# Matmuls without a reader ahead of the first score products and in the first post chain of a decoder layer

### Which function is being tuned?

```python
def reference(x, ctx_4096, ...):
    x = _layernorm(x + _L0_attn_ref(x, ln_w, ln_b, Wq, Wk, Wv, Wo), axis=-1)
    x = _layernorm(x + _L0_xattn_ref(x, ctx_4096, ...), axis=-1)   # matmul(fake_quant(x), fake_quant(ctx))
    x = _layernorm(x + _L0_ffn_ref(x, ...), axis=-1)               # (silu(x @ Wg) * (x @ Wu)) @ Wd
    return x
```

### What was edited?

A new step, "warm", is put into the plan ahead of nine steps, after all else has been ordered. In it TensorE waits until the output projection's weights are there and until the one bank act_bank has been emptied by its last reader, and then issues a number of bf16 matmuls of 128x128 by 128x512 into act_bank. Nothing reads the products; no other engine takes part. There are 20 ahead of the first "max", 6 ahead of ("max", (0, 1, 0)), 10 ahead of the first "st", and 6 each ahead of attn_T, attn_proj, ln_T, ctx_mm and x2_T of the first sequence and ahead of ("ffn", (0, 0)).

```diff
+WARM_LEAD = (20, 6, 10)
+WARM_POST = (6, 6, 6, 6, 6, 6)
...
-    return split_units(plan)
+    warm = dict(zip([("max", (0, 0, 0)), ("max", (0, 1, 0)), ("st", (0, 0))] +
+                    [(kind, 0) for kind in ("attn_T", "attn_proj", "ln_T", "ctx_mm", "x2_T")] + [("ffn", (0, 0))],
+                    WARM_LEAD + WARM_POST))
+    out = []
+    for step in split_units(plan):
+        if warm.get(step):
+            out += [("warm", warm[step])]
+        out += [step]
+    return out
...
+            def keep_busy(count):
+
+                pe.wait_ge(w_ready, 2)
+                if aring.n >= 1:
+                    pe.wait_ge(abank_done, aring.n)
+                for _ in range(count):
+                    pe.matmul(act_bank[:, :], ident16[:, :], wo_q[:, 0, :], start=True, stop=True)
+
             for kind, i in plan:
+                if kind == "warm":
+                    keep_busy(i)
```

### What does the profiler show before the change?

One profiled execution on the slowest core, in us unless ns is written; L12 is line 12 of the kernel. 1 busy time (PEld: TensorE's weight loads), 2 busy tenths in 40 slices (PEclk: granted clock), 3 DMA queues, 4 the chain that ended last, 5 costly groups with the idle time before them and its releaser, 6 DMA issues.

```text
span 327.7 us, 4185 instructions
## 1 busy us (share of the span) xinstructions
PE 218.4 (67%) x1366; PEld 122.8 (37%) x1366; DVE 206.6 (63%) x476; ACT 172.1 (53%) x286; POOL 107.0 (33%) x114
## 2 busy tenths in 40 slices
PE   0013564046766675676693846999888859999992
PEld 0013453011222222222232224666566314888740
DVE  1899779479498888888867764544336572533233
ACT  1589645842389794976527353877643502233200
POOL 1159899180044442433011121244421220222200
PEclk9999999555599999999876676999979989999998
DMA  7950658999100000000000000000000000000001
GB/s 211 404 223 0 227 197 86 97 145 88 9 3 2 0 1 3 0 3 1 3 0 1 0 0 4 0 3 0 2 0 2 0 1 32 34 2 0 2 25 40
DMA packets 10933, 15.16 MB, mean 46 GB/s; under 512 B 1440, under 2 KB 8512, under 8 KB 10400
## 3 DMA queue, kind: packets, MB, share of 16 engines
q1 hardware_dynamic: 10912, 14.89, 21.0%
HBM read 12.20 MB, written 2.62 MB: 45 GB/s over the span
## 4 chain that ended last, share of the span: by engine, by line
PE 45%; DVE 29%; DMA 8%; issue 7%; ACT 6%; POOL 2%; SPq 2%; DVEq 0%; ACTq 0%; POOLq 0%
PE dve_bank L716 18%; PE dve_bank L739 4%; DMA qk_stack<-qk_scratch 4%; DVE mrow L1208 4%; DVE region_a L1229 4%; PE pv_bank L739 3%; PE pv_bank L652 3%; DVE mhalf L1215 3%; PE dve_bank L594 3%; DVE stats L1028 2%; DMA qk_stack<-maxT 2%; PE st_bank L624 2%; DMA ident<-cst 2%; DVE nibbles L1053 2%; PE dve_bank L548 2%
## 5 line engine op out<-in xcount | busy, mean ns | idle before, releaser
L716 PE MATMUL dve_bank<-tern,w_gu 128*128 128x256 f16 (+1 forms) x528 | 62.0, 279 | 0.4 <-DVEq L1311 0.4
L1208 DVE TENSOR_REDUCE mrow<-dve_bank 128x2 f32<-128x512 f32 x64 | 43.0, 688 | 22.5 <-PE dve_bank L594 20.5
L716 PEld LDWEIGHTS dve_bank<-tern,w_gu 128*128 128x128 f16 (+1 forms) x528 | 53.3, 103 | 10.3 <-DVEq L1311 1.4
L950 POOL TENSOR_TENSOR w_gu<-region_a,w_gu 128x512 f16<-128x512 f32 (+1 forms) x24 | 26.6, 1108 | 59.6 <-ACT w_gu L784 59.6
L594 PE MATMUL dve_bank<-qk_stack 128*128 128x256 f16 x128 | 29.0, 327 | 23.1 <-DMA qk_stack<-qk_scratch 8.8
L877 ACT ACTIVATE probs<-st_bank 128x1024 f32<-128x1024 f32 x32 | 32.6, 1019 | 20.6 <-PE st_bank L638 20.6
L962 POOL TENSOR_TENSOR rstd<-mv,small 128x1 f32<-128x1 f32 x16 | 9.3, 579 | 80.8 <-DVE mv L1031 80.3
L1229 DVE TENSOR_TENSOR region_a<-nib,st_bank 128x512 f32<-128x512 bf16 (+2 forms) x35 | 22.5, 643 | 12.3 <-ACT nib L857 11.1
L1307 DVE SCALAR_TENSOR_TENSOR trig<-trig,dve_bank 128x256 f32<-128x256 f32 (+1 forms) x22 | 9.3, 421 | 31.6 <-ACT trig L922 31.4
L522 PE MATMUL act_bank<-ident,tmp 128*128 128x128 bf16 x48 | 5.9, 261 | 34.8 <-DVE tmp L1122 24.8
L857 ACT ACTIVATE nib<-st_bank 128x512 bf16<-128x512 f32 (+2 forms) x35 | 19.8, 565 | 13.2 <-PE st_bank L627 12.9
(11 more groups left out here) (172 smaller groups left out, 425.6 us busy)
## 6 DMA issues: line engine op xcount, KB each, us to landing
w_gu<-ctx SPq DMA_DIRECT2D x2, 1024.0 KB, 11.2
qk_stack<-qk_scratch SPq DMA_DIRECT2D x8, 256.0 KB, 9.0
region_a<-wT SPq DMA_DIRECT2D x1, 1536.0 KB, 8.7
state<-x SPq DMA_DIRECT2D x2, 512.0 KB, 6.4
region_a<-woT SPq DMA_DIRECT2D x1, 1024.0 KB, 11.6
out<-state SPq DMA_DIRECT2D x4, 256.0 KB, 2.0
packed_down<-qd SPq DMA_DIRECT2D x1, 768.0 KB, 7.6
w_gu<-qg SPq DMA_DIRECT2D x1, 688.0 KB, 5.0
```

What stands on the lines that cost most here:

```text
L716: last = pe.matmul(dve_bank[k][0:w, m * S:(m + 1) * S], lhs, rhs[:, c, tokens], start=(c == 0 and n == 0), stop=(c == DC - 1 and n == 2))
L950: pool.tensor_tensor(low, w_f32[0:kk, n % 2, 0:nn], high, ALU.subtract).then_inc(low_w, 1)
L1208: dve.tensor_reduce(mrow[:, q, 0, 2 * pair:2 * pair + 2], dve_bank[k][:, :].rearrange("p (e k) -> p e k", e=2), AX.X, ALU.max).then_inc(ba ...
```

### How fast was the old version?

| what | value |
|---|---|
| time, median of 3 runs | 328.43 us (327.45 to 328.92) |
| profiled execution: its own time, its span | 329.48 us, 327.7 us |
| TensorE (PE) matmul busy | 218.4 us (67% of the span) |
| VectorE (DVE) busy | 206.6 us (63%) |
| ScalarE (ACT) busy | 172.1 us (53%) |
| mean granted clock of TensorE | 0.892 |
| shares of the chain that ended last | PE 45%, DVE 29%, DMA 8%, issue 7%, ACT 6% |

### What was predicted before the run?

TensorE mostly waits and VectorE's chain leads until the first feed-forward step, so early gains should reach the end. Gains of 5.0 us against costs of 3.4, partly discounted, gave 2.1 us net: 326.3 us, range 323.3 to 329.6.

### Did it help?

Change in run time: +1.4%.

The change makes the kernel slower: 332.81 us median (331.97 to 334.96, four runs) against 328.68 us (four runs) for the kernel before, measured beside it. The ratio is 1.0136 with a 95% interval of 1.0074 to 1.0199; that is 4.5 us by the ratio and 4.1 us by the medians. The profiled execution took 332.27 us with a span of 330.5 us, 2.8 us above the 327.7 us of the kernel before, so the two traces hold part of the measured difference, and not all of it. Its mean granted clock rose all the same, from 0.892 to 0.919.

What follows compares the result with a forecast made beforehand.

Steps and rivals of the forecast that it cites:

- gains of 5.0: Lead and post chain: faster matmuls if the clock is up, summed to 5.0 us won.
- costs of 3.4 us: Six ahead of the feed-forward step, 1.4 us, and ten ahead of the scores, up to 2 us.
- if the clock is up: Condition on the gains in the lead, post chain and first feed-forward step, which sum to 5.0 us.
- 1.1, 1 and 0.9 us of gains: Post chain: turns of x2 1.1 us, ln_T and unpacking about 1 us, first feed-forward step 0.9 us.
- 1.4 us of cost: Ahead of the first feed-forward step: the six added matmuls fill no wait and cost 1.4 us.
- The 0.9 us won at the feed-forward step: First feed-forward step: 2.78 us instead of 3.69 if the clock is up, 0.9 us won.
- about 2 us, at ln_T and at the transposes of x2: Post chain: turns of x2 take half, 1.1 us won; ln_T and the unpacking behind it about 1 us.
- The six ahead of attn_proj: At attn_proj: the six delay it by what its faster matmuls give back.
- 2.0 us of gains: Lead: if the clock is up, the first score stage gives 1.5 us and the maxima 0.5.
- up to 2 us for the ten matmuls ahead of the first scores: Ahead of the first scores: ten need 2.3 us at full clock, 4.2 at half, against 2.09 us of waiting.
- The way to the other side: Scores, ctx_mm, feed-forward step: clock does not hold between groups, each paid at half clock; 332 us; chance of slower 0.17.

### Why was the prediction wrong?

Forecast was a gain of 2.1 us, as gains of 5.0 against costs of 3.4 us with part of the latter left out; the kernel lost 1.36%, about 4.5 us of 328.68. The step that failed is the condition "if the clock is up", on which all gains stood and by which the six matmuls ahead of the first feed-forward step were priced. The groups were expected to keep TensorE at 2.4 GHz through the post chain. In the trace the clock was up at attn_proj, in ctx_mm's own products and at the first transposes of x2, but the groups ahead of ln_T, of ctx_mm and of the first feed-forward step were executed at 1.2 GHz, and the transposes of ln_T and the start of the feed-forward step ran at 1.2 GHz all the same. From attn_T to the second feed-forward step the forecast had 1.6 us won (1.1, 1 and 0.9 us of gains, 1.4 us of cost); the trace has 3.14 us lost (46.45 against 43.31 us). The two traces differ by 2.8 us over the whole span; the rest of the measured loss is in no trace and stays open.

- **Main cause: the six matmuls straight ahead of the first feed-forward step.** TensorE waits 3.1 us for VectorE one step earlier, at maxT, and from there has work without a gap. The six come behind that wait and put 2.56 us at half clock on the chain that ends last; the feed-forward step began 2.65 us later than before (203.31 against 200.66 us), where the step ahead of it, maxT, began only 0.10 us later. The forecast had seen that they fill no wait but priced them at full clock, 1.4 us. Moved ahead of maxT, the same six left the kernel at 0.9988 times its old time (0.9954 to 1.0022) instead of 1.0136. From the transposes of x2 to the second feed-forward step the trace of the change takes 15.90 us and that with the six moved 11.83; in the kernel before and in six kernels with other choices of groups it was 12.93 to 14.49 us. Put in alone where the change has them, the six cost 0.62% (0.22 to 1.02). They are not the whole loss: with these six left out and all other groups kept, the kernel was still 1.06% slower (0.42 to 1.69), and its step ran at half clock for most of 4.57 us. So what the move brought back is the path's 2.56 us and the clock at the step together.
- **The 0.9 us won at the feed-forward step.** It took 3.76 us against 3.69. The clock was still 0.50 when it began, after 4.1 us of gapless work, and reached 1.00 in it. With the six moved into the wait the clock was 1.00 ahead of it, and the step took the 2.78 us that had been forecast.
- **The other five groups of the post chain.** They were to bring about 2 us, at ln_T and at the transposes of x2. Ahead of ln_T TensorE had waited 1.88 us; the six there ran at half clock and did not fit, a cost that the sum did not have, and the transposes behind them began 0.62 us later (179.00 against 178.38 us) and still ran at half clock. The transposes of x2 won 0.56 us, half of the forecast 1.1. The six ahead of attn_proj took 1.46 us and its eight matmuls fell from 3.33 to 1.89 us, 1.44 us less, as forecast; but the six first wait for both halves of the turned rows, where the projection had needed one, and what follows the projection began 0.83 us later against attn_T. With these five groups alone the kernel measured 1.14% slower (0.63 to 1.65). Traces with them take about 1.4 us longer from attn_T to the second feed-forward step than traces without, on means whose ranges overlap; where the rest of the 1.14%, 3.8 us, goes is not shown.
- **The lead.** The forecast set 2.0 us of gains against up to 2 us for the ten matmuls ahead of the first scores, so next to nothing net, and the trace agrees: the steady score stage began 0.36 us earlier. The clock came up as hoped (of the 34 us from 58 to 92 us, 31.9 were at half clock before and 17.6 in the change, summed from windows of 1 us), but the maxima are paced by VectorE, which took 2.48 us for four in a row at full clock and 2.68 us before, and the ten took 3.5 us of a wait of 2.1. The three groups of the lead alone measured 0.68% slower (0.19 to 1.17), 0.33% by the medians; the 20 and 6 alone measured no difference (1.0017, 0.9983 to 1.0052), and the ten alone 0.51% (0.07 to 0.94), 0.21% by the medians, with nothing of it in its trace. Whether the lead costs time is open.
- **The way to the other side had been named**: each group paid at half clock, about 2 us at the scores and 2.5 us each at ctx_mm and the feed-forward step, 332 us in all. Its mechanism is in part the one that the trace shows, but that its 332 us meets the measured 332.81 so closely is partly luck. Of its three costs the trace has one, 2.55 us at the feed-forward step; the six ahead of ctx_mm ran at half clock and were made up by faster products and a shorter wait behind them (0.03 us lost by the transposes of x2), and the scores' delay was gone by 91 us. It deserved more than its chance: the kernel before already ran at half clock for some 20 of the 27 us from 175 to 202 us, and a group of six is 2.6 us of work at that clock.

The prices of a matmul were right. In the change six took 1.29 us from start to start at full clock (164.97 to 166.26 us) and 2.56 us at half. The Trainium skill, "TensorE: Matmul & The Clock Gate", Part 1: The HAM clock gate, gives 426.7 and 215.7 ns between starts of matmuls with 512 columns; the trace agrees, with 427 and 215 ns. The same section says that the moment at which the clock changes depends on where the control stands when the matmuls begin, so that one kernel differs between runs. The runs here agree: the mean granted clock of the kernel before lay between 0.892 and 0.908 over 23 runs.

The groups measured by themselves do not add up: the five of the post chain (1.14%), the six at the feed-forward step (0.62%) and the three of the lead (0.68%) make 2.44%, and together they measured 1.36% (0.74 to 1.99). With intervals of 0.4 to 0.6 percentage points to either side, the shares are known only roughly.

### What carries over to other kernels?

Work that is to keep an engine's clock up belongs ahead of the instruction that waits, not ahead of the one that should become faster: find in the timeline which instruction carries the idle time, and check that the filler at the lower clock still ends inside it. Here that brought the kernel back to its old time and no further. Price a filler at the clock that the trace shows at its place, not at the clock that it is meant to bring. And a higher mean clock (0.892 to 0.919 here) is no time won: ask which stretches TensorE paces.

### What did the runs show of the hardware that was not expected?

- Gapless work raised the clock after very different times. Ahead of the first feed-forward step TensorE began at 199.1 to 199.2 us in both kernels. In the window of 202 to 204 us the granted clock was still 0.50 in the change, and 0.87 in the kernel before, with TensorE busy 2.00 of 2.00 us in both. The row of the kernel before (microseconds, busy time of TensorE, of its weight loads, of VectorE, ScalarE and GpSimd with instructions, granted clock, DMA share, GB/s):

```profile
202.00:204.00 2.00, 2.00 (x18) 1.69 (x17) 0.67 (x2) 0.54 (x2) 1.16 (x1) 0.87 0.00 0
```

- It differed as much where no filler stood between maxT and that step: the same 24 matmuls behind the same instructions took between 3.45 us (with the ten alone) and 4.74 us (with the ten and the six at that step left out) in seven profiles, the kernel before among them.
- The long score stage, which no group touches, lost its clock in some executions and not in others: in the profile with the six ahead of the first feed-forward step left out it fell to 0.57 between 104 and 107 us, in the one with these six moved ahead of maxT it stayed at 1.00 from 92 to 173 us. One and the same kernel, the one before, ran between 327.18 and 331.66 us in 23 of 25 runs. A single profile here can't carry a difference of 1 or 2 us; the comparison of the same stretch in several can.
